# Tail of a layer kernel: turned tile copied earlier, scaling of the last tile moved, small products and four sums moved to GpSimd

**Trace summary.** How to read it: one execution, slowest core, us unless ns; L and a number is a source line. 1 busy time by engine, 2 the same in 40 slices (tenths; PEclk the granted TensorE clock), 3 DMA queues, 4 the chain that set the end, 5 groups by cost and what they waited for, 6 DMA issues and landing times.

```text
span 1445.9 us, 26820 instructions; the slowest of 8 cores (1437.0 to 1445.9 us)
## 1 busy us (share of the span) xinstructions
PE 1308.9 (91%) x6734; PEld 471.1 (33%) x6734; DVE 1356.2 (94%) x2325; ACT 1334.4 (92%) x1548; POOL 799.6 (55%) x873
## 2 busy tenths in 40 slices
PE   5887889899998999889998999989998999899878
PEld 4322223233332333323332333323332333333234
DVE  6899999899999999999999999999999999999964
ACT  5799999899999999999999999999999999999842
POOL 4211112397537963496535965496637973496940
PEclk9999999999999999999999999999999999999999
DMA  8999879745763546425753236523573245326631
GB/s 240 177 200 165 162 102 236 161 107 161 196 169 89 146 135 202 122 69 155 199 142 88 84 114 203 138 77 107 185 147 88 88 147 167 109 75 212 180 139 59
DMA packets 153209, 207.61 MB, mean 144 GB/s; under 512 B 119971, under 2 KB 119971, under 8 KB 139942
## 3 DMA queue, kind: packets, MB, share of 16 engines
q1 hardware_dynamic: 151526, 187.02, 44.9%
q0 software_dynamic: 1536, 18.88, 10.3%
HBM read 173.08 MB, written 37.76 MB: 146 GB/s over the span
## 4 chain that ended last, share of the span: by engine, by line
issue 30%; DVE 25%; PE 22%; ACT 8%; POOL 6%; DMA 6%; DVEq 1%; SPq 1%; POOLq 0%; ACTq 0%
PE pacc L787 16%; DVE srow L807 10%; DVE srow L811 9%; ACT srow L962 6%; PE sg L698 4%; DMA x_r<-x_in 2%; DVE st L830 2%; DVE x_ln L811 2%; DMA srow<-x_in 1%; DMA wbuf<-wscr 1%; DVE x_ln L807 1%; PE pacc L778 1%; POOL tmp L1239 1%; POOL x_r L1240 1%; DMA optT<-opb 1%
## 5 line engine op out<-in xcount | busy, mean ns | idle before, releaser
L962 ACT ACTIVATE srow<-srow,nm 128x2048 f32<-128x2048 f32 x404 | 816.1, 2022 | 25.4 <-DVE srow L811 24.3
L811 DVE TENSOR_SCALAR_CACHE_REDUCE srow<-sg,nm 128x1024 f32<-128x1024 f32 x404 | 506.2, 1278 | 11.2 <-PE sg L698 8.3
L807 DVE TENSOR_SCALAR_CACHE_REDUCE srow<-sg 128x1024 f32<-128x1024 f32 x404 | 482.7, 1214 | 11.1 <-PE sg L698 5.1
L698 PE MATMUL sg<-kb,qb 64*128 64x512 bf16 x2048 | 310.9, 380 | 77.1 <-DVE srow L811 33.6
L962 ACT ACTIVATE x_ln<-x_ln,nm 128x2048 f32<-128x2048 f32 x108 | 219.2, 2029 | 10.9 <-DVE x_ln L811 10.3
L787 PE MATMUL pacc<-wbuf,optT 128*128 128x512 bf16 x928 | 220.7, 381 | 3.9 <-DVE x_r L942 1.9
L787 PE MATMUL pacc<-hT,wbuf 128*128 128x512 bf16 x768 | 183.2, 381 | 5.0 <-ACT kb L1000 0.8
L1214 POOL TENSOR_TENSOR opb<-tmp,alpha 128x512 bf16<-128x512 f32 x56 | 58.1, 1044 | 196.4 <-DVE alpha L908 103.8
L698 PEld LDWEIGHTS sg<-kb,qb 64*128 64x128 bf16 x2048 | 63.1, 94 | 301.4 <-issue 301.3
L787 PE MATMUL pacc<-xkT,wbuf 128*128 128x512 bf16 (+1 forms) x672 | 144.0, 359 | 4.7 <-DVE fv L934 1.4
L811 DVE TENSOR_SCALAR_CACHE_REDUCE x_ln<-sg,nm 128x1024 f32<-128x1024 f32 x108 | 138.2, 1280 | 8.1 <-PE sg L698 5.2
(11 more groups left out here) (120 smaller groups left out, 1581.0 us busy)
## 6 DMA issues: line engine op xcount, KB each, us to landing
wbuf<-wscr SPq DMA_DIRECT2D x93, 1024.0 KB, 5.7
x_r<-x_in SPq DMA_DIRECT2D x46, 512.0 KB, 8.5
wscr<-wpk POOLq DMA_DIRECT2D x14, 1024.0 KB, 14.5
out_tm<-x_r SPq DMA_DIRECT2D x56, 256.0 KB, 3.3
hscr<-kb SPq DMA_DIRECT2D x24, 256.0 KB, 19.8
x_ln<-x_in SPq DMA_DIRECT2D x8, 512.0 KB, 20.1
srow<-x_in SPq DMA_DIRECT2D x6, 512.0 KB, 19.9
srow<-wscr SPq DMA_DIRECT2D x3, 1024.0 KB, 6.6
```

The costliest lines, as they stand in the source:

```text
L698: mm = e.matmul(sg[(2 * n + ab) % 3][:, h * 512:(h + 1) * 512], qb[r0:r0 + 64, qo:qo + 128], kb[r0:r0 + 64, ko + h * 512:ko + (h + 1) * 51 ...
L807: e.tensor_scalar(s_rows(r, 0), src, 1.0, BIG, op0=OP.mult, op1=OP.min, accum_out=col).then_inc(s_row, 1)
L811: e.tensor_scalar(s_rows(r, 1), src, 1.0, nm[:, (r % 4) * 2:(r % 4) * 2 + 1], op0=OP.mult, op1=OP.min, accum_out=col).then_inc(s_row, 1)
L962: e.activation(s_full(r), s_full(r), AF.Exp, bias=nm[:, (r % 4) * 2 + 1:(r % 4) * 2 + 2], scale=-1.0, accum_out=zb[:, zc:zc + 1]).then_inc ...
```

**Timings so far.**

| | before |
|---|---|
| median of 3 runs | 1443.91 us |
| the profiled execution's own time | 1447.44 us |
| its span, slowest core (8 cores 1437.0 to 1445.9) | 1445.9 us |
| busy: PE, DVE, ACT, POOL | 91%, 94%, 92%, 55% |
| last window's last score to the end | about 1378.6 to 1445.9 us |
| granted clock, 1380 to 1392, 1392 to 1405, 1405 to 1421, 1421 to 1446 us | 1.00, 0.87, 0.89, 0.97 |
| line 908, product of 128 x 64 on DVE, 7 of them | 0.22 us each |
| line 896, product of 128 x 16 on DVE, 4 of them | 0.54 to 2.30 us, median 0.93 us |
| line 946, sum of 128 x 512 f32 on DVE; line 1221, a sum of that size on POOL | 0.69 us; 1.28 us |
| line 867, one of the three operations that make half a mix, on DVE | 0.69 us |
| PE, from the tail's second F stage to its last matmul | 1420.76 to 1441.95 us |

**Computes.**

```python
def attn(x):                        # 16 heads of 64
    q, k, v = split((x @ w_in.T + b_in).reshape(b, l, 16, -1), 3, axis=-1)
    att = einsum('blhd,bmhd->blmh', q, k) / 8
    att = softmax(att, axis=2)                      # over the 2048 keys m
    opt = einsum('blmh,blhd->blhd', att, v)         # v of the row l itself
    return opt.reshape(b, l, 1024) @ w_out.T + b_out

def ffn(x):
    x_prev = x shifted by one row, zeros first
    xr = mu_r * x + (1 - mu_r) * x_prev
    xk = mu_k * x + (1 - mu_k) * x_prev
    return sigmoid(xr @ W_r.T) * (square(relu(xk @ W_k.T)) @ W_v.T)

x = x + attn(layernorm(x))
x = x + ffn(layernorm(x))
```

**Change tried.** In the last window the small products `alpha` of tiles 0 to 2, and in windows 0 to 6 the whole `alpha`, are made by GpSimd ahead of its first multiplication by them; VectorE keeps the reciprocals, two of which stand one slot later. The scalings of layernorm of tiles 0 and 1 stand at slots 49 and 53 in place of 48 and 50. In the tail the turned `opt` is copied ahead of the mixing of tile 2, the second half of that mixing stands behind the statistics of the last tile, the scaling of the last tile stands behind the evictions of two R groups, and the sums of the last gate for tiles 0 and 1 are made by GpSimd.

```diff
@@ last_block @@
-        put((20, 36, 51)[lt], "alpha", 7, lt)
+        put((21, 37, 51)[lt], "alpha", 7, lt)
...
-            put(o_at + 5, "norm", "ln2", 7, lt)
+            put((49, 53)[lt], "norm", "ln2", 7, lt)
@@ last_stages @@
...
     add(("turn7", 0))
     add(("grp", "F", 7, 5, 0))
+    add(("turn7", 1))
+    add(("grp", "F", 7, 6, 0))
     add(("mixk", 7, 2, 0))
-    add(("grp", "F", 7, 6, 0))
-    add(("turn7", 1))
-    add(("mixk", 7, 2, 1))
     add(("grp", "F", 7, 7, 0))
...
     add(("ln2", 7, 3))
-    add(("norm", "ln2", 7, 3))
+    add(("mixk", 7, 2, 1))
     add(("mixr", 7, 2))
     add(("grp", "R", 7, 1, 0))
-    for half in range(2):
-        add(("grp", "R", 7, half, 1))
+    add(("grp", "R", 7, 0, 1))
+    add(("norm", "ln2", 7, 3))
+    add(("grp", "R", 7, 1, 1))
+    add(("grp", "G", 7, 0, 0))
     add(("turn7", 2))
-    add(("grp", "G", 7, 0, 0))
+    add(("grp", "G", 7, 1, 0))
     add(("mixk", 7, 3, 0))
-    add(("grp", "G", 7, 1, 0))
+    add(("grp", "G", 7, 0, 1))
     add(("mixk", 7, 3, 1))
-    for half in range(2):
-        add(("grp", "G", 7, half, 1))
+    add(("grp", "G", 7, 1, 1))
     add(("grp", "F", 7, 0, 1))
@@ post_groups @@
     put(1, "recip", w)
-    mid(2, "alpha", w)
@@ vector @@
-                e.wait_ge(s_al, 14 + 2 * lt + 1)
-                e.tensor_tensor(alpha[:, zo:zo + 16], zb[:, zo:zo + 16], rz[:, 16 * lt:16 * lt + 16],
-                                op=OP.mult).then_inc(s_al, 1)
+                if lt == 3:
+                    e.wait_ge(s_al, 21)
+                    e.tensor_tensor(alpha[:, zo:zo + 16], zb[:, zo:zo + 16], rz[:, 48:64],
+                                    op=OP.mult).then_inc(s_al, 1)
...
-                    e.wait_ge(*ev(g))
-                    xh = xw(a, c)[:, b * 512:(b + 1) * 512]
-                    e.tensor_tensor(xh, r7(k), xh, op=OP.add).then_inc(s_fin7, 1)
+                    if c >= 2:
+                        e.wait_ge(*ev(g))
+                        xh = xw(a, c)[:, b * 512:(b + 1) * 512]
+                        e.tensor_tensor(xh, r7(k), xh, op=OP.add).then_inc(s_fin7[1], 1)
@@ gpsimd, ahead of the scaling of V @@
+                e.wait_ge(s_al, 14 + 2 * lt + 1)
...
+                e.tensor_tensor(alpha[:, zo:zo + 16], zb[:, zo:zo + 16], rz[:, 16 * lt:16 * lt + 16],
+                                op=OP.mult).then_inc(s_al, 1)
                 e.wait_ge(s_al, 14 + 2 * lt + 2)
...
+                        e.tensor_tensor(alpha[:, zo:zo + 64], zb[:, zo:zo + 64], rz[:, :], op=OP.mult).then_inc(s_al, 1)
                         e.wait_ge(s_al, 2 * a + 2)
...
+                elif what == "G" and a == 7 and c < 2:
+                    e.wait_ge(*ev(g))
+                    xh = xw(a, c)[:, b * 512:(b + 1) * 512]
+                    e.tensor_tensor(xh, r7(4 * b + c), xh, op=OP.add).then_inc(s_fin7[0], 1)
```

More of the change, by code:

```diff
@@ L140, in last_stages @@
     add(("mixr", 7, 1))
-    for c in range(3):
+    for c in range(4):
         add(("grp", "F", 7, c, 0))
-    add(("grp", "F", 7, 3, 0))
     add(("alpha", 7, 3))
@@ L472, in build_program @@
     s_ka7 = sem("last_ka_made")
-    s_fin7 = sem("last_sum_made")
+    s_fin7 = [sem("last_sum_made_pool"), sem("last_sum_made_dve")]
     s_head = [sem("x_head%d" % i) for i in range(HEAD)]
@@ L890, in _ @@
                 e.wait_ge(s_exp, 448 + 16 * (lt + 1))
-                if lt == 0:
-                    e.wait_ge(s_vp, 48)
                 zo = 64 + 16 * lt
+                e.wait_ge(s_al, 14 + 2 * lt)
                 e.reciprocal(rz[:, 16 * lt:16 * lt + 16], zb[:, zo:zo + 16]).then_inc(s_al, 1)
-                e.wait_ge(s_al, 14 + 2 * lt + 1)
-                e.tensor_tensor(alpha[:, zo:zo + 16], zb[:, zo:zo + 16], rz[:, 16 * lt:16 * lt + 16],
-                                op=OP.mult).then_inc(s_al, 1)
+                if lt == 3:
+                    e.wait_ge(s_al, 21)
+                    e.tensor_tensor(alpha[:, zo:zo + 16], zb[:, zo:zo + 16], rz[:, 48:64],
+                                    op=OP.mult).then_inc(s_al, 1)
             elif kind == "recip":
@@ L900, in _ @@
                 e.wait_ge(s_exp, 64 * (w + 1))
+                if w > 0:
+                    e.wait_ge(s_al, 2 * w)
                 e.reciprocal(rz[:, :], zb[:, (w % 2) * 64:(w % 2) * 64 + 64]).then_inc(s_al, 1)
[L902 to L909, removed]
             elif kind == "ev":
@@ L1130, in _ @@
                 _, w, lt = item
+                e.wait_ge(s_al, 14 + 2 * lt + 1)
+                zo = 64 + 16 * lt
+                if lt == 0:
+                    e.wait_ge(s_vp, 48)
+                    e.wait_ge(s_xr, 56)
+                e.tensor_tensor(alpha[:, zo:zo + 16], zb[:, zo:zo + 16], rz[:, 16 * lt:16 * lt + 16],
+                                op=OP.mult).then_inc(s_al, 1)
                 e.wait_ge(s_al, 14 + 2 * lt + 2)
-                if lt == 0:
-                    e.wait_ge(s_xr, 56)
                 for half in range(2):
@@ L1202, in _ @@
                     if k == 0:
+                        e.wait_ge(s_al, 2 * a + 1)
+                        if a >= 2:
+                            e.wait_ge(s_vp, 8 * (a - 1))
+                        zo = (a % 2) * 64
+                        e.tensor_tensor(alpha[:, zo:zo + 64], zb[:, zo:zo + 64], rz[:, :], op=OP.mult).then_inc(s_al, 1)
                         e.wait_ge(s_al, 2 * a + 2)
@@ L1351, in _ @@
                 elif what == "G" and a == 7:
-                    e.wait_ge(s_fin7, 4 * b + c + 1)
+                    e.wait_ge(s_fin7[c // 2], 2 * (c % 2) + b + 1)
                     t0 = (a % 4) * 512 + c * 128
```

**Outcome.** Run time stayed within half a per cent, down by 0.46%.

The changed kernel took 1438.37 us (median of 5 runs, 1437.78 to 1440.75) against 1444.51 us for the kernel before. The ratio is 0.9954, with a 95% interval of 0.9943 to 0.9966. It is faster by about 6 us. In a few runs one die of the chip showed a lower granted clock and the time was longer; the ratios leave these out, but for one run of 1454.47 us of the kernel with the sums back on VectorE, without which its median would be 1442.2 us in place of 1442.7 us.

The account below looks back on a forecast made before the run. TensorE was taken as the bound in windows 0 to 6 and from the second F stage, with gains between: 3 + 1 - 0.5 in the last window, 1.3 + 3.2 + 1.5 in the tail, 9.5 us, so 1434.4 us, range 1428.5 to 1440.

Parts of the forecast that it names:

- Windows 0 to 6, almost nothing: Windows 0 to 6: TensorE bounds the slots making alpha, so taking a 0.22 us product off VectorE gains almost nothing.
- The products off the path, 3 us: Last window: small products moved to GpSimd can't hold VectorE up; the 2.30 us one and two shorter save 3 us.
- The scaling of tile 1 later, about 1 us: Last window: the scaling held ScalarE 1.47 us for GpSimd's factors, ready three slots later; about 1 us counts.
- my rival for a slower kernel: Full GpSimd delays O sums and tile 2 statistics, its sums hold the last tile's mixes: 1447 us; slower: 0.04.
- GpSimd takes back 0.5 us: Last window: three more small products on GpSimd, in a stretch without idle time, cost about 0.5 us.
- The tail, 1.3 + 3.2 + 1.5 = 6 us: Tail: gains from the copy moved ahead (1.3), the scaling behind two evictions (3.2) and the clock coming back (1.5).
- The copy moved ahead: Tail: copying the turned opt before half a mix shortens TensorE's 2.29 us wait, gaining about 1.3 us.
- The scaling behind two evictions: Tail: removes TensorE's 3.34 us wait for the first R eviction almost whole; counted as 3.2 us.
- The clock: Tail: sixteen matmuls after the long wait took 5.30 us, about 3.5 at full clock; up to 1.5 us back.
- the gates: Tail: TensorE's 1.88 us wait for the gates between mixes and sums gains little; counted as 0.
- The sums on GpSimd, 0: Tail: sums of 0.69 us leave VectorE but take 1.28 us on GpSimd and hold the mixes; counted as 0.
- The sum forecast for the last window, -3.5 us: Last window: 3 us from products and 1 us from the scaling, less 0.5 us that GpSimd takes back.

**Why the prediction was right in its range and wrong in its parts.**

The main cause of the gain is the order of the tail. With that order alone the kernel took 0.9954 of the time before, the ratio of the whole change, and from the last score to the second F stage every kernel with it took 34.4 to 34.7 us against 40.8 us. The main cause why the gain is 6 us and not 9.5 us is a wait that the change brought in: the reciprocal of tile 1 waited 3.72 us for GpSimd, TensorE stood idle for 3.57 us, and its next eight matmuls took 3.43 us in place of 1.89 us, at a granted clock of 0.53. With the wait taken away, and nothing else changed, the kernel took 0.9923 of the time before, and the stretch from the last 128 x 64 reciprocal, early in the last window, to the end was 4.5 us shorter.

- **Direction, range.** Faster was forecast, 1434.4 us with 1428.5 to 1440. It took 1438.37 us, two thirds of the gain that was forecast.
- **Windows 0 to 6, almost nothing.** Borne out as far as it can be seen: the difference is below the spread of the cores. The reason given, that TensorE is the bound there, was not tested.
- **The products off the path, 3 us: the step that failed**, in the sentence "On GpSimd it can't hold VectorE up". It did, by a semaphore. I read the removed wait and the removed product in the diff, and not the added wait in front of the reciprocal, which makes VectorE wait until GpSimd's own list has come to the product before. Up to the last score the products cost 3.25 us in place of gaining 3. With the wait taken away they gain 1.55 us as a median: 1.4 us against cores where the clock had held behind the product of 2.30 us, 3.0 us against those where it had fallen. Of the 3 us that I had counted, then, about half is given back anyway: the 0.8 us of tile 0, for one, are gone three scores later.
- **The scaling of tile 1 later, about 1 us.** With the two scalings moved and nothing else ahead of the last score, 1.0 us as a median: 1.2 us on cores where the clock held, nothing on those where it fell, and no more than the 0.9 us by which two kernels with the same lists differ. The scalings of tiles 0 and 1 were not run apart. Behind the sum stands a larger gain of 2.7 us, of which 1.5 us went into a new wait: the statistics of tile 2 for GpSimd's O sum. That wait was in my rival for a slower kernel, and it came, but mostly with the scalings and not with the products.
- **GpSimd takes back 0.5 us.** Measured 0.5 us: with the products on GpSimd the statistics of tile 2 wait 1.94 to 2.00 us for its O sum, with the products back on VectorE 1.42 to 1.45 us, core by core.
- **The tail, 1.3 + 3.2 + 1.5 = 6 us.** Measured 6.3 us to the second F stage, but no run separates the terms; their sizes are read from the traces. The copy moved ahead: the wait of 2.29 us ahead of O is gone and the wait ahead of the turning grew from 0.34 to 1.25 us, so 1.4 us, by the mechanism forecast. The scaling behind two evictions: the wait of 3.34 us is gone whole, and the four R groups run through. The clock was mis-sized. Behind that long wait the 16 matmuls had taken 3.61 us on four cores, which had nothing to gain, and 5.30 to 6.45 us on the other four, so that 1.5 us is a middle of 0 to 2.8. And the clock had fallen behind the wait ahead of O as well, which I had not counted: there 16 matmuls had taken 5.2 to 5.3 us on seven cores and take 3.8 us after. Against that, the gates, which I had put at no change, wait 3.0 us in place of 2.2 us. The sum agrees in part by luck.
- **The sums on GpSimd, 0.** Right for the gates, and for the reason given: TensorE waits 1.5 us twice with the sums on either engine, and a mix operation of 0.69 us took 1.50 us beside GpSimd's sum. Wrong behind them: with the sums back on VectorE the same stretch grew by 1.6 us, by a wait of 0.36 us in the second F stage and a fall of the clock on four of 8 cores. Before the change this stage also took only 25.2 us, so against before little of it is gained (0.2 us); the new order needs the sums away to keep it.

The sum forecast for the last window, -3.5 us, is what the kernel without the wait shows against before (166.25 to 162.8). Against the kernel with the tail's order alone, whose lists are those of before up to there, it is 2.55 us. The terms behind it were partly others than mine, and the agreement is in part luck.

**What to carry to other kernels.**

When an operation moves to another engine, read what the old engine now waits for: a shared counter that both engines step makes each wait for the other's list, and an operation of 0.22 us at the wrong place in a list cost 4.5 us; give each engine its own semaphore. In a tail that TensorE bounds, first take away the waits in front of it by order alone: that needed no faster operation, and gave back the clock as well. And compare a fixed stretch on all cores, where the time of the whole varies by more than the terms in question; look at each core and not at the median alone, since one wait cost 2.2 us on some cores and 1.6 us more on others.

**What was not expected of the hardware.**

- A product of 128 x 16 on VectorE took 2.29 and 2.30 us in two kernels, each time until two consecutive GpSimd instructions were both through, the first of which had begun 0.02 and 0.05 us ahead of it: it did not end between them. The reciprocal of the same size, which reads one tile, took 0.25 us beside GpSimd work of the same kind.
- The same wait cost the clock on some cores and not on others. Behind a wait of 0.36 us, itself behind one of 1.5 us, 56 matmuls took 7.94 us on four cores of one kernel and 6.27 us on the other four (granted clock 0.71 from 1415 to 1420 us on one of the slow ones). Waits of 1.49 and 1.52 us were followed by no fall on any core of the changed kernel. Of the waits of 2.2 us at tile 1 before the change, five of 8 were followed by one; of the waits of 3.3 us in the tail, four of 8; of the waits of 3.5 us that the change brought in, all 8.
